# A decoder layer on one core: TensorE multiplies a tile of zeros, 74 small products in seven places

## What was changed

VectorE's first instruction now sets a tile `idle_tile` (128 x 128, float32) to zero. A new helper multiplies that tile by itself into the first 128 columns of a PSUM bank, a given number of times. These products start a new accumulation each time, so what they write is overwritten by the next real use of the bank. TensorE issues 26 first of all, ahead of its first wait for operands; 5 ahead of the first transposes of x; 6 ahead of the first slot; 8 after `x2_to_features(0)`; 14 ahead of `down(4)`; 12 ahead of `x2_to_features(1)` and 3 behind it. The real products keep their order.

```diff
+        idle_tile = sb("idle_tile", [P, P])
...
+        idle_set = sem("idle_set")
...
+            def keep_busy(count, bank):
+
+                for _ in range(count):
+                    pe.matmul(bank[:, 0:P], idle_tile[:, :], idle_tile[:, :], start=True, stop=True)
...
+            pe.wait_ge(idle_set, 1)
+            keep_busy(26, wo_bank[0])
             pe.wait_ge(la_ready, 1)
             lora(WQ, 0)
             lora(WK, 0)
             lora(WV, 0)
+            keep_busy(5, wo_bank[0])
             pe.wait_ge(got_ident, 16)
             pe.wait_ge(mask_cast, 1)
             x_to_features(0)
+            keep_busy(6, wo_bank[0])
             for s in range(UNITS):
...
             x2_to_features(0)
+            keep_busy(8, claim("gate", 0))
             turn_probs(UNITS - 1)
...
             gate_up(6)
+            pe.wait_ge(k_copied, 4)
+            keep_busy(14, wo_bank[0])
             down(4)
...
             down(7)
+            keep_busy(12, claim("gate", IB))
             x2_to_features(1)
+            keep_busy(3, claim("gate", IB))
             for ib in range(IB):
                 gate_up(IB + ib)
...
+            v.memset(idle_tile[:, :], 0.0).then_inc(idle_set, 1)
             lora_low(0)
             sum_weights(WQ, 0)
```

## The program it belongs to

```python
x = layernorm(x + attention(x))      # RMS norm; Q, K, V, O with LoRA; rotary; 16 heads of 128, window 64
x = layernorm(x + wkv(k=x, v=ctx))   # aa, bb, pp carried over 128 steps, a running maximum in pp
x = layernorm(x + ffn(x))            # silu(gate) * up, then down; 1024 wide

# ffn: the weights are interpolated from control points
inter = jax.nn.silu(einsum('bsh,ih->bsi', x, gate_w)) * einsum('bsh,ih->bsi', x, up_w)
return einsum('bsi,hi->bsh', inter, down_w)
```

## Where the time went without the edit

| | |
|---|---|
| time, median of 3 | 431.43 us (431.29 to 432.86) |
| the profiled execution | 432.8 us; its span 431.0 us |
| busy in the span: PE, PEld | 375.7 us (87%), 336.9 us (78%) |
| busy: DVE, ACT, POOL | 300.3, 255.3, 279.2 us |
| mean granted TensorE clock | 0.959 |
| chain that ended last | PE 58%, DVE 11%, POOL 9%, issue 8%, ACT 4% |
| TensorE's longest waits | 9.8 us (first, for la), 5.8, 4.1, 4.0, 2.8, 2.0 us |

### Profiler output for the unedited kernel

How to read it: one execution, slowest core, us unless ns; L and a number is a source line. 1 busy time by engine, 2 the same in 40 slices (tenths; PEclk the granted TensorE clock), 3 DMA queues, 4 the chain that set the end, 5 groups by cost and what they waited for, 6 DMA issues and landing times.

```text
span 431.0 us, 7173 instructions
## 1 busy us (share of the span) xinstructions
PE 375.7 (87%) x2384; PEld 336.9 (78%) x2384; DVE 300.3 (70%) x490; ACT 255.3 (59%) x634; POOL 279.2 (65%) x234
## 2 busy tenths in 40 slices
PE   0586899999999999999998899799878984949993
PEld 0375899999989999999997788698767863848882
DVE  0759787777878975576665778796972799756434
ACT  4357687777677757776767965797631365112230
POOL 3259568687586766879868799799910359911431
PEclk9999899999999999999999999999988989777997
DMA  8834463745642000415352442330100000000101
GB/s 273 304 140 161 165 227 113 260 151 187 245 140 67 19 1 29 154 34 187 104 181 70 167 147 89 122 117 12 49 2 2 0 1 1 2 0 0 50 0 50
DMA packets 13860, 43.33 MB, mean 101 GB/s; under 512 B 1600, under 2 KB 5568, under 8 KB 12288
## 3 DMA queue, kind: packets, MB, share of 16 engines
q1 hardware_dynamic: 11264, 29.63, 19.8%
q0 software_dynamic: 1728, 12.58, 9.1%
q10 hardware_dynamic: 832, 0.66, 0.5%
HBM read 29.23 MB, written 13.63 MB: 99 GB/s over the span
## 4 chain that ended last, share of the span: by engine, by line
PE 58%; DVE 11%; POOL 9%; issue 8%; ACT 4%; POOLq 0%; DVEq 0%; ACTq 0%
PE ring L360 10%; PE ring L362 10%; PE ring L361 10%; PE to_bank L478 5%; PE s_bank L461 4%; PE wo_bank L360 3%; PE wo_bank L361 3%; PE wo_bank L362 3%; PE to_bank L470 2%; DVE straight L947 2%; PE ring L403 1%; POOL unit_bufs L1353 1%; POOL coef L1370 1%; PE s_bank L458 1%; DVE stats L1017 1%
## 5 line engine op out<-in xcount | busy, mean ns | idle before, releaser
L1334 POOL TENSOR_TENSOR turned<-turned,cst 128x512 f32<-128x512 f32 x64 | 83.8, 1320 | 29.3 <-ACT turned L665 28.6
L947 DVE TENSOR_TENSOR straight<-ring,cst 128x512 f32<-128x512 f32 x64 | 43.8, 685 | 40.1 <-ACT turned L665 40.1
L360 PE MATMUL ring<-xt_hi,wset 128*128 128x512 f32 x128 | 53.2, 415 | 3.9 <-issue 1.6
L1353 POOL TENSOR_TENSOR unit_bufs<-unit_bufs,row_inv 128x512 f32<-128x512 f32 x32 | 33.3, 1040 | 30.3 <-DVE row_inv L999 30.3
L362 PE MATMUL ring<-xt_hi,wset 128*128 128x512 f32 x128 | 51.5, 403 | 0.0
L361 PE MATMUL ring<-xt_lo,wset 128*128 128x512 f32 x128 | 51.4, 402 | 0.0
L957 DVE TENSOR_TENSOR unit_bufs<-straight,turned 128x512 f32<-128x512 f32 x48 | 48.3, 1009 | 2.6 <-POOL turned L1334 2.6
L686 ACT ACTIVATE unit_bufs<-s_bank,neg_max 128x128 f32<-128x128 f32 x128 | 45.3, 372 | 7.7 <-DVE neg_max L992 7.7
L664 ACT ACTIVATE turned<-ring 64x512 f32<-64x512 f32 x64 | 38.2, 596 | 15.6 <-PE ring L362 14.7
L1348 POOL TENSOR_TENSOR wset<-early,wset 128x512 fp32r<-128x512 f32 x31 | 43.8, 1423 | 3.4 <-ACT wset L678 3.4
L360 PE MATMUL ring<-wset,xt_hi 128*128 128x256 f32 x128 | 36.8, 287 | 7.4 <-DVE straight L947 4.0
(11 more groups left out here) (195 smaller groups left out, 1101.2 us busy)
## 6 DMA issues: line engine op xcount, KB each, us to landing
stash<-wset SPq DMA_DIRECT2D x6, 1536.0 KB, 6.1
wset<-stash POOLq DMA_DIRECT2D x6, 1536.0 KB, 7.9
early<-in_w_qkv_dram SPq DMA_DIRECT2D x8, 512.0 KB, 3.5
stash<-wset SPq DMA_DIRECT2D x6, 512.0 KB, 2.9
wset<-stash POOLq DMA_DIRECT2D x6, 512.0 KB, 4.3
early<-in_w_qkv_dram SPq DMA_DIRECT2D x8, 256.0 KB, 3.5
early<-in_w_o_dram SPq DMA_DIRECT2D x8, 256.0 KB, 2.6
early<-in_lora_b_dram SPq DMA_DIRECT2D x9, 192.0 KB, 2.9
```

Of the source, the lines that this page charges most:

```text
L360: pe.matmul(dst, lh, rh, start=first, stop=False, skip_group_check=True)
L947: v.tensor_tensor(straight[m][:, :, :], bank_of(("proj", u, m))[:, :].rearrange("p (b t) -> p b t", b=GB), rope_cos[m].unsqueeze(1).to_bro ...
L1334: gp.tensor_tensor(turned[m][:, :, :], turned[m][:, :, :], rope_sin[m].unsqueeze(1).to_broadcast([P, GB, T]), ALU.mult).then_inc(turned_re ...
L1353: gp.tensor_tensor(prob[u % 2][:, :, :], prob[u % 2][:, :, :], row_inv[:, :].unsqueeze(2).to_broadcast([P, GB, T]), ALU.mult).then_inc(pro ...
```

## Expected

TensorE, busiest at 87% of the span and the chain itself before the end, was taken to bound the kernel through its clock. Terms 0.9 + 2.4 + 1.3 + 0.9 = 5.5 us off 431.4 gave 425.9 us, range 423.8 to 429.0.

## On the chip

New time over old: 0.9862, so faster.

The changed kernel takes 425.97 us (median of 4, 425.45 to 428.63) against 432.14 us before (median of 4, 431.29 to 433.03): ratio 0.9862, 95% interval 0.9842 to 0.9882, so 1.2 to 1.6% faster. The predicted time was 425.9 us.

The account below looks back on a forecast made before the run.

Parts of the forecast that it names:

- The tail: From the last transposes of x to the end: 0.9 us won on the transposes, 2.4 us on the products behind them.
- The fit: Ahead of the tail's wait: 12 products on zeros cost 2.7 us against 4.09 us of idleness, leaving about 1.4 us.
- The middle: After the first group's transposes: 8 fillers (1.8 us) fit in 2.78 us; work from 324.84 shrinks, 1.3 us won.
- The 14 products ahead of `down(4)`: Fillers in the middle, where GpSimd sets the pace: they win nothing.
- The start: First projections, at 18.63 us: of 2.4 us saved, perhaps 0.9 us is let through, an estimate.
- The first twelve projections: At 18.63 us, behind the start's fillers: they would save 2.4 us.
- VectorE or the loads: Behind the twelve projections: VectorE and the weight loads let only perhaps 0.9 us of the 2.4 us through.
- The 26 products ahead of everything: At the start: they take about 9 us, half at the low clock, ending near the first real product at 9.8 us.
- the sum: Whole kernel: 0.9 + 2.4 + 1.3 + 0.9 = 5.5 us won, from 431.4 to 425.9 us.

## Afterwards

### Why the prediction was right

The kernel is 1.4% faster (432.14 to 425.97 us) because TensorE's clock is no longer at 1.2 GHz at three moments at which TensorE itself sets the end. Before, the work behind three waits ran at half speed: the first projections, the work behind the first group's last transposes, and the last transposes with the first dozen feed-forward products. With products on zeros in these waits it runs at full speed: the first record of the projections took 0.47 us for 0.76, that of the probabilities' transposes 0.66 for 1.11, the last transposes 1.09 for 1.98. Low stretches are left elsewhere. Granted clock (the last but two of the columns) behind the last wait, of before and then of after:

```profile
385.00:390.00 5.00, 3.58 (x10) 2.60 (x9) 1.38 (x2) 1.00 (x3) 0.00 (x0) 0.50 0.00 0
```

```profile
380.00:390.00 10.00, 9.10 (x46) 1.00 0.01 2
```

The Trainium skill (TensorE: Matmul & The Clock Gate, section "Back-to-back issue gap") gives the start-to-start time of an isolated matmul as its columns over 1.2 GHz at the low clock, and over 2.4 GHz plus 2.5 ns at the high one. For 512 columns that makes an estimate of 0.427 and 0.216 us; the traces have 0.43 and 0.23 us.

- **The tail (from the last transposes of x to the end), foreseen as 0.9 us on the transposes and 2.4 us on the products: right, with 3.19 us in the two traces.** The last transposes took 1.09 us for 1.98, the first twelve products stepped at 0.23 us for 0.43. It is shown to be the 15 products around these transposes: with them alone the tail took 44.16 us, with the whole change 44.20 and 44.18, and without only the first 26 products 44.15. Without the 15 it took 47.39, 46.36 and 46.27 us in three kernels, so a tail like that of before loses 2.1 to 3.2 us. The forecast was read from the trace with the longest of these. The fit was right too: 12 products took 2.84 us, foreseen as 2.7, in a wait of about 4.1.
- **The middle (from the first group's x transposes to those of the second group into `wo_bank`), foreseen as 1.3 us: right, with 1.29 us.** The 8 products ended 0.99 us before the wait did. The win isn't lost in the scans behind: these are a chain of GpSimd and VectorE that starts with TensorE's transposes into `wo_bank`, and it moved forward as a whole. With the 8 products alone the stretch took 20.72 us for 22.02, and the kernel 430.24 us for 432.61.
- **The 14 products ahead of `down(4)`, foreseen as worth nothing: right as a gain, but they aren't free.** They end 2.7 us before `down(4)`, which found the high clock (0.39 us for the first record, 0.58 before), and GpSimd set the pace all the same: 34.09 us for the scans, 34.05 to 34.08 without the 14. But in two of four traces with them the clock fell instead in the `down` products from 371 or 373 us on, which are on the chain, and the scans took 35.2 and 35.3 us. Since no kernel left out only these 14, that they cause it is an inference.
- **The start, foreseen as 0.9 us: too small, and its reason partly wrong.** The first twelve projections did win 2.4 us, as foreseen, and began 0.54 us earlier; 2.9 us were ahead at 28 us of the span. Between these two traces 1.6 us were left at the 55 us mark, not 0.9. Against the two other kernels without products at the start (45.74 and 45.77 us for the stretch, before 46.18) it is 1.1 to 1.2 us, so the miss is smaller than the two traces say. What was lost went at TensorE's next long wait, of 4.04 us in both traces: the changed kernel was 2.95 us ahead when the wait ended, and 1.69 us once its clock was back (0.11 of it from the earlier first product), since the low clock lasted longer there. It was not VectorE or the loads that held it back, as the prediction had it. Granted clock (the last but two of the columns) by windows, of before and then of after:

```profile
40.00:45.00 5.00, 0.96 (x7) 0.94 0.93 356
45.00:50.00 5.00, 5.00 (x28) 0.72 0.30 106
```

```profile
40.00:45.00 5.00, 3.53 (x16) 0.57 0.50 208
45.00:50.00 5.00, 5.00 (x22) 0.74 0.48 149
```

- **The 26 products ahead of everything, foreseen as part of the start's gain: they do nothing.** Without them the kernel took 425.81 us, with them 425.78 us, measured together. The 6 matmuls on LoRA factors from 10 us on, at the low clock, with the 5 and 6 products on zeros around the first transposes, lift the clock in time for the projections. The 26 may even do harm when the operands come late: in one trace they ended 1.63 us too early, the clock was low at the first projection and the start won nothing (45.78 us to the 55 us mark, without products there 45.74 to 46.18). That the gap is the cause is an inference.
- **What the sum missed: 0.55 us between 310 and 320 us.** The transposes of y take 1.09 us for 1.80 behind a wait of 2.01 us that has no products on zeros, and the stretch takes 9.69 us for 10.24. All five traces with products on zeros at the start have this (1.09 to 1.28 us), and the three without them don't (1.80 to 1.91). In four of the five the clock fell there too, by the granted clock 0.8 to 1.4 us after the transposes had begun; in the three without it fell 0.1 to 0.2 us after. With the start's products alone the scores behind them took the low clock instead (1.91 us for eight records, in the changed kernel 1.05), and that cost nothing by the next cut. The time in the span at which they begin isn't what counts: in one of the five these transposes began at 313.83 us, before at 313.80. Why the fall comes later behind such a start is open.

The sum was 5.5 us, and the medians moved by 6.2, the two traces by 6.8: the start's term was 0.7 too small and the 0.55 us was missing, while the large terms were within 0.1. That 425.9 us was met to a tenth is luck: the sum was taken from 431.4 us, the median of three runs, and the kernel before came to 432.14 with the fourth, which made up for the 0.7 us that the sum lacked. By their ratios, the start's 37 products alone won 2.3 us (0.9947), the 8 in the middle 2.1 (0.9952) and the last 15 won 2.7 (0.9938), 7.1 in sum against 6.0 and 6.4 for all in two measurements (0.9862, 0.9853); their intervals allow that. No kernel kept the added waits without the products; that the gain is the clock's is read from the steps of the same matmuls.

### What to carry to other kernels

Look for work on the critical chain that steps at half speed behind a wait of TensorE: that is what filling the wait can win. It can be read off a trace beforehand, but one trace can be a microsecond off. Fill from the end of the last real work to about a microsecond before the release (here 1.0 to 1.4 us were left and the clock held), and only where TensorE's work behind the wait sets the end. Elsewhere leave the clock to fall: fill that holds it through a stretch where it isn't needed may let it fall in the next one, as in two of four traces here, though no kernel tested that alone.

### What the runs showed of the hardware

The idle time before it doesn't tell alone whether the clock falls, or for how long it stays low. The same instruction, behind the same wait, in the changed kernel and in its repeat:

```profile
347.84 0.66 PE L362 MATMUL ring<-xt_hi,fw_hi 128*128 128x512 f32 x1 [1.78 <-DVE turned L1178]
```

```profile
347.40 0.47 PE L362 MATMUL ring<-xt_hi,fw_hi 128*128 128x512 f32 x1 [1.79 <-DVE turned L1178]
```

It runs at the low clock in one and at the high one in the other, and the products behind a wait of 3.26 us ran wholly at the high clock in the first (at 370.21) and fell midway in the second. The Trainium skill (TensorE: Matmul & The Clock Gate, section "Why this matters for your kernels") advises against idle gaps over about 3 us; here the low clock is seen behind gaps of 1.8 us, and not behind one of 3.26 us, and the measurement decides: three microseconds aren't a safe bound. Low stretches also differ in length from one execution to the next under the same code: one tail without products on zeros took 47.39 us, two others 46.36 and 46.27, one middle 23.46 for 22.02. So single traces of one kernel differ by 1 to 1.5 us in such a stretch, as much as one of these groups of products wins.
